# Order of the expert stage, job-wise weight turns and an earlier flag test in a cross-attention and expert kernel

## What was changed

- The flag is tested directly behind the main path on ScalarE and VectorE; the output additions stand behind the branch, for both paths. TensorE tests it behind its last product, as before.
- The weights are repeated 32 times by VectorE (`w_rep`, in the room of `k_sb`), and each job's are turned by one 128 x 128 transpose in place of eight narrow matmuls. Jobs 0 and 1 are repeated and scaled one by one, the others in pairs, between the down products.
- `turn_hidden(4)` and `turn_hidden(7)` move between down products; the turns of jobs 5 and 3 move behind gate and up of job 7; the logits of the last tile move ahead of the turn of job 2.
- The first SiLU and its table load move ahead of the copies of job 4; the exponential of the last odd tile moves behind the copies of job 3; gate and up of job 5 are split around the last output projection.
- VectorE: early products in pieces of 2, 1, 1, 1 jobs instead of 3 and 2; the last routing is one piece; `token_weights` and `token_delta` move; the cleaning of the normalised x is one instruction instead of two.

```diff
-TURN_ORDER = (0, 1, 2, 5, 3, 4, 6, 7)
-HIDDEN_ORDER = {0: 1, 1: 1, 2: 1, 5: 2, 6: 3, 3: 4, 4: 4, 7: 5}
-WT_BANKS = (6, 7, 1, 3)
+TURN_ORDER = (0, 1, 2, 5, 3, 6, 4, 7)
+HIDDEN_ORDER = {0: 1, 1: 1, 2: 2, 5: 3, 3: 4, 6: 5, 7: 6, 4: 7}
+WEIGHED_ORDER = (1, 2, 3, 3, 4, 4, 5, 5)
+WT_BANKS = (6, 3, 4, 4, 6, 6, 1, 1)
...
 # ScalarE
+                        if not general and w == 1:
+                            act.wait_ge(q_clean, 3)
+                            queries_spread(slice(2, 3))
                         if w + 1 < windows:
                             keys_saved(w + 1, 1)
...
-                        if tile is not None and odd:
+                        if tile is not None and odd and w < windows - 1:
                             exp_logits(tile)
...
                             early_saved(2 + c, 0)
                             early_saved(2 + c, 1)
+                        if c == 1:
+                            if tile is not None:
+                                exp_logits(tile)
+                            nc.scalar.activation(warm[:], ident[0:1, 0:1], ACT.Silu)
+                            silu_early(slice(0, FIRST))
...
-                for j in range(FIRST - 1):
-                    hidden_turned(j)
                 tokens_turned(NT - 1)
-                hidden_turned(2)
-                hidden_turned(5)
+                hidden_turned(0)
                 exp_logits(NT - 1)
                 nc.scalar.activation(warm[:], ident[0:1, 0:1], ACT.Silu)
                 silu_late(7)
-                for j in (3, 4, 6, 7):
+                for j in TURN_ORDER[1:]:
                     hidden_turned(j)
-                act.wait_ge(s.y_psum, 1)
-                nc.scalar.copy(y_half, PS[OWN:OWN + S, DOWN_BANK, 0:H]).then_inc(s.y_half, 1)
             run(main, False)
             act.wait_ge(flag_ready, 1)
             flag = act.value_load(flag_i[0:1, 0:1])
...
+            act.wait_ge(main.y_psum, 1)
+            nc.scalar.copy(y_half, PS[OWN:OWN + S, DOWN_BANK, 0:H]).then_inc(y_half_ready, 1)
...
 # VectorE
-                hidden_early(slice(0, FIRST))
+                hidden_early(slice(0, 2))
+                dve.wait_ge(s.silu_ready, 2)
+                hidden_shared()
                 token_raw(last)
                 token_delta(last)
                 token_moments(last)
+                hidden_early(slice(2, 3))
                 token_first(last)
                 hidden_late(5)
+                dve.wait_ge(s.silu_ready, 3)
+                hidden_early(slice(3, 4))
+                for stage in range(3):
+                    route(last, stage)
                 hidden_late(6)
-                dve.wait_ge(s.silu_ready, 3)
-                hidden_early(slice(FIRST, EARLY))
-                hidden_shared()
-                route(last, 0)
-                route(last, 1)
-                hidden_late(7)
-                route(last, 2)
                 dve.wait_ge(s.pos_psum, 1)
...
+                repeat_weights(slice(0, 1))
+                repeat_weights(slice(1, 2))
...
+                weigh_hidden(slice(0, 1))
+                weigh_hidden(slice(1, 2))
                 hidden_late(7)
+                repeat_weights(slice(2, 4))
+                hidden_early(slice(4, 5))
+                for i in range(1, JOBS // 2):
+                    weigh_hidden(slice(2 * i, 2 * i + 2))
+                    if i + 1 < JOBS // 2:
+                        repeat_weights(slice(2 * i + 2, 2 * i + 4))
...
 # TensorE
                 gate_up(5, 0)
+                gate_up(5, 1, (0,))
                 project_output(last)
-                gate_up(5, 1)
+                gate_up(5, 1, (1,))
...
                 turn_tokens(last)
-                turn_hidden(2)
-                pe.wait_ge(s.hT_saved, 1)
-                turn_hidden(5)
                 pe.wait_ge(s.xnT_ready, NT)
                 logits(last)
+                turn_hidden(2)
+                pe.wait_ge(s.h_ready, HIDDEN_ORDER[5])
                 gate_up(7, 0)
                 gate_up(7, 1)
-                pe.wait_ge(s.hT_saved, 3)
-                turn_hidden(3)
-                turn_hidden(4)
-                turn_hidden(6)
...
                 positions(range(last))
-                turn_hidden(7)
+                pe.wait_ge(s.hT_saved, 1)
+                turn_hidden(5)
+                pe.wait_ge(s.hT_saved, 2)
+                turn_hidden(3)
                 pe.wait_ge(s.sh_ready, 1)
-                pe.wait_ge(s.hT_saved, 6)
+                pe.wait_ge(s.hT_saved, 3)
                 mm(PS[0:OWN, DOWN_BANK, 0:H], sh_gu[:, 0], sd_sb, start=True, stop=False, skip_group_check=True)
                 positions((last,)).then_inc(s.pos_psum, 1)
-                pe.wait_ge(s.weights_ready, 2)
-                for i in range(JOBS // 2):
-                    for g in range(2):
-                        for e in range(GE):
-                            expert = (2 * i + g) * GE + e
-                            ins = mm(PS[e * FS:(e + 1) * FS, WT_BANKS[i], g * 128:(g + 1) * 128],
-                                     w_halves[:, expert:expert + 1].to_broadcast([128, FS]), ident[:], start=True, stop=True)
+                turn_hidden(6)
...
+                turn_weights(0)
+                pe.wait_ge(s.hT_saved, TURN_ORDER.index(6) + 1)
+                turn_weights(1)
+                down(0)
+                pe.wait_ge(s.hT_saved, TURN_ORDER.index(3) + 1)
+                turn_weights(2, 3)
+                down(1)
+                turn_hidden(4)
+                turn_hidden(7)
+                turn_weights(4, 5)
+                down(2)
+                down(3)
+                turn_weights(6, 7)
+                for j in range(4, JOBS):
+                    ins = down(j)
```

More of the change, by code:

```diff
@@ L57 @@
 JOB_BANKS = ((7, 7), (7, 7), (7, 4), (4, 5), (4, 5), (0, 1), (2, 3), (0, 1))
-TURN_BANKS = (6, 4, 5, 4, 5, 6, 2, 0)
-TURN_ORDER = (0, 1, 2, 5, 3, 4, 6, 7)
-HIDDEN_ORDER = {0: 1, 1: 1, 2: 1, 5: 2, 6: 3, 3: 4, 4: 4, 7: 5}
-WT_BANKS = (6, 7, 1, 3)
+TURN_BANKS = (6, 4, 5, 4, 2, 6, 3, 0)
+TURN_ORDER = (0, 1, 2, 5, 3, 6, 4, 7)
+HIDDEN_ORDER = {0: 1, 1: 1, 2: 2, 5: 3, 3: 4, 6: 5, 7: 6, 4: 7}
+WEIGHED_ORDER = (1, 2, 3, 3, 4, 4, 5, 5)
+WT_BANKS = (6, 3, 4, 4, 6, 6, 1, 1)
 DOWN_BANK = 5
@@ L74, in __init__ @@
         self.piece_in = [one(f"piece_in{i}_") for i in range(SLOTS)]
-        self.out_done = one("out_done")
         self.dve_step = one("dve_step")
@@ L89, in __init__ @@
         self.wT_psum, self.hw_ready = one("wT_psum"), one("hw_ready")
-        self.y_psum, self.y_half, self.y_ready = one("y_psum"), one("y_half"), one("y_ready")
+        self.y_psum = one("y_psum")
 def build(nc, x_in, ctx_in, mask_in, wq_in, wk_in, wv_in, early_in, pack_in, wgu_in, wd_in, out):
@@ L164, in build @@
         ctx_head = room_h[:, 0:HEADS * KH * HEAD].rearrange("p (b k t) -> p b k t", b=HEADS, k=KH)
-        k_sb = sb("k_sb", [128, 2, KH, CW])
+        room_k = sb("room_k", [128, max(2 * KH * CW, JOBS * 128)])
+        k_sb = room_k[:, 0:2 * KH * CW].rearrange("p (b j t) -> p b j t", b=2, j=KH)
+        w_rep = room_k[:, 0:JOBS * 128].rearrange("p (g e f) -> p g e f", g=JOBS, e=GE)
         room_v = sb("room_v", [128, max(2 * CH * NH * VW, JOBS * SUB * 128)])
@@ L203, in build @@
         wsum = sb("wsum", [S, 1])
-        w_halves = sb("w_halves", [128, E // 2])
         w_slots = sb("w_slots", [128, SLOTS - 1, PIECE])
@@ L220, in build @@
         mean_psum, gate_ready = sem("mean_psum"), sem("gate_ready")
+        y_half_ready, y_own_ready, y_ready, out_done = sem("y_half_ready"), sem("y_own_ready"), sem("y_ready"), sem("out_done")
         main, redo = Signals(sem, ""), Signals(sem, "_g")
@@ L298, in _ @@
                 load_piece(sp, s, p, KH * B - HEADS)
-            sp.wait_ge(s.y_ready, 1)
-            sp.dma_start(out, y_sb).then_inc(s.out_done, 16)
-            sp.wait_ge(s.out_done, 16)
+            sp.wait_ge(y_ready, 1)
+            sp.dma_start(out, y_sb).then_inc(out_done, 16)
+            sp.wait_ge(out_done, 16)
         @block.gpsimd
@@ L344, in general @@
                 s = redo
-                pool.wait_ge(main.out_done, 16)
+                pool.wait_ge(main.y_psum, 1)
                 set_ones()
@@ L498, in side @@
                             sum_head(1, 0)
-                        if not general and w == 1:
-                            act.wait_ge(q_clean, 3)
-                            queries_spread(slice(2, 3))
                         if not general and 0 < w < windows - 1:
@@ L545, in run @@
                         side(w, c)
-                silu_early(slice(0, FIRST))
                 nc.scalar.activation(sh_gu[:, 0], sh_gu[:, 0], ACT.Silu).then_inc(s.silu_ready, 1)
@@ L569, in _ @@
             with act.If(flag != 0):
-                act.wait_ge(main.out_done, 16)
+                act.wait_ge(main.y_psum, 1)
                 run(redo, True)
-                act.wait_ge(redo.out_done, 16)
+                act.wait_ge(redo.y_psum, 1)
+            act.wait_ge(main.y_psum, 1)
```

(89 more changed lines are left out.)

3 lines of the change are left out of this document (removed).

## The computation

```python
x = x + attention(layernorm(x), ctx)      # 8 x 56 tokens, 1500 keys, 16 heads of 16, LayerNorm of the output
x = x + ffn(layernorm(x))
# ffn, per token:
scores   = sigmoid(x @ gate_w)                       # 64 experts
topk_ids = best 6 within the best 4 of 8 groups of (scores + bias)
topk_w   = 2.5 * scores[topk_ids] / sum(scores[topk_ids])
valid    = position of the token in its expert's queue < CAP   # queue over all 448 tokens
y        = sum over chosen experts of topk_w * valid * (silu(x @ w_gate[e]) * (x @ w_up[e])) @ w_down[e]
y       += (silu(x @ ws_gate) * (x @ ws_up)) @ ws_down          # shared expert
```

## Baseline

| what | value |
|---|---|
| median of 3 runs | 147.72 us (147.62 to 148.04) |
| the profiled execution, its time | 147.7 us |
| the profiled execution, its span on the slowest core | 145.1 us |
| spans of the 8 cores | 144.6 to 145.1 us |
| TensorE busy | 133.7 us, 92% |
| VectorE busy | 87.7 us, 60% |
| ScalarE busy | 79.2 us, 55% |
| GpSimd busy | 10.7 us, 7% |

### One profiled run, no edit

How to read it: one execution, slowest core, us unless ns; L and a number is a source line. 1 busy time by engine, 2 the same in 40 slices (tenths; PEclk the granted TensorE clock), 3 DMA queues, 4 the chain that set the end, 5 groups by cost and what they waited for, 6 DMA issues and landing times.

```text
span 145.1 us, 4218 instructions; the slowest of 8 cores (144.6 to 145.1 us)
## 1 busy us (share of the span) xinstructions
PE 133.7 (92%) x1748; PEld 88.4 (61%) x1748; DVE 87.7 (60%) x294; ACT 79.2 (55%) x133; POOL 10.7 (7%) x24
## 2 busy tenths in 40 slices
PE   5999998998999989999999999999989897989980
PEld 5985666765767756756666556575544345566640
DVE  1564882899364981689872068677248879855010
ACT  4005959359776679667567648665534848610010
POOL 7204000000000210000310000011000011000000
PEclk9999999999999999999999999999999999999998
DMA  4799999999999999999999100059999999700000
GB/s 107 202 298 318 299 349 304 334 317 328 329 322 309 347 312 327 322 307 314 294 318 304 61 5 2 5 125 325 268 269 324 350 319 315 311 15 7 0 5 27
DMA packets 7455, 34.07 MB, mean 235 GB/s; under 512 B 878, under 2 KB 3350, under 8 KB 5766
## 3 DMA queue, kind: packets, MB, share of 16 engines
q1 hardware_dynamic: 7142, 33.45, 73.2%
q10 hardware_dynamic: 288, 0.28, 0.8%
HBM read 33.67 MB, written 0.06 MB: 233 GB/s over the span
## 4 chain that ended last, share of the span: by engine, by line
PE 76%; DVE 11%; ACT 6%; issue 3%; POOL 1%; POOLq 0%; ACTq 0%; DVEq 0%
PE PS L975 14%; PE PS L894 12%; PE PS L883 10%; PE PS L911 9%; PE PS L1184 7%; PE PS L929 6%; PE PS L987 4%; PE PS L938 2%; PE PS L1014 2%; PE PS L1034 2%; ACT p_sb L417 2%; PE PS L982 1%; PE PS L960 1%; PE PS L1173 1%; DVE rden L657 1%
## 5 line engine op out<-in xcount | busy, mean ns | idle before, releaser
L417 ACT ACTIVATE p_sb<-PS,sc_bias,sc_scale 125x896 f32<-125x896 f32 (+1 forms) x24 | 26.3, 1096 | 17.9 <-PE PS L911 17.9
L642 DVE TENSOR_SCALAR p_sb<-p_sb 125x896 f32<-125x896 f32 (+1 forms) x24 | 15.0, 624 | 24.5 <-ACT p_sb L417 24.4
L894 PE MATMUL PS<-wv_raw,ctx_tail 128*125 128x256 f32 (+1 forms) x96 | 25.2, 396 | 0.0
L975 PE MATMUL PS<-w_slots,ownT 128*64 128x384 f32 x112 | 20.5, 496 | 0.8 <-ACT room_q L455 0.5
L883 PE MATMUL PS<-ctx_tail,wk_raw 128*128 128x376 f32 x56 | 20.6, 491 | 0.0
L894 PEld LDWEIGHTS PS<-wv_raw,ctx_tail 128*125 128x125 f32 (+1 forms) x96 | 16.7, 187 | 4.0 <-ACT k_sb L398 0.6
L911 PE MATMUL PS<-q_bd,k_sb 32*125 32x112 f32 (+1 forms) x384 | 16.9, 290 | 1.3 <-ACT k_sb L398 1.1
L929 PEld LDWEIGHTS PS<-p_sb,room_v 125*32 125x32 f32 (+1 forms) x768 | 10.9, 109 | 9.9 <-issue 8.1
L392 ACT ACTIVATE room_h<-room_h 128x1124 f32<-128x1124 f32 x14 | 15.9, 1137 | 0.0
L314 POOL TENSOR_TENSOR rstd<-var_eps,neg_half 112x1 f32<-112x1 f32 (+1 forms) x10 | 7.2, 722 | 109.7 <-DVE var_eps L606 109.7
L911 PEld LDWEIGHTS PS<-q_bd,k_sb 32*125 32x125 f32 (+1 forms) x384 | 12.7, 183 | 3.9 <-ACT k_sb L398 1.4
(11 more groups left out here) (148 smaller groups left out, 150.8 us busy)
## 6 DMA issues: line engine op xcount, KB each, us to landing
w_slots<-in_wgu SPq DMA_DIRECT2D x7, 1536.0 KB, 12.4
room_h<-in_ctx SPq DMA_DIRECT2D x8, 1124.0 KB, 10.6
w_slots<-in_wd SPq DMA_DIRECT2D x4, 1536.0 KB, 17.3
ctx_tail<-in_ctx SPq DMA_DIRECT2D x7, 376.0 KB, 8.5
room_h<-in_wgu SPq DMA_DIRECT2D x1, 1536.0 KB, 7.9
pack<-in_pack SPq DMA_DIRECT2D x1, 1168.5 KB, 17.1
ctx_tail<-in_ctx SPq DMA_DIRECT2D x2, 188.0 KB, 6.2
x_sb<-in_x SPq DMA_DIRECT2D x1, 336.0 KB, 7.3
```

The costliest lines, as they stand in the source:

```text
L417: nc.scalar.activation(p_sb[0:r, n % 2].rearrange("p (g x) -> p g x", g=NG4), PS[0:r, S_BANK:S_BANK + GR, 0:KH * PAIR], ACT.Exp, bias=sc_b ...
L642: nc.vector.tensor_scalar(p, p, EXP_MIN, EXP_MAX, ALU.max, ALU.min).then_inc(s.p_ready, 1)
L894: ins = mm(PS[0:rows[c], K_BANK[half], c % 2 * H:(c % 2 + 1) * H], ctx_tail[:, w % TAILS, k, keys], wv_raw[:, k], start=(k == 0), stop=(k ...
L975: ins = mm(PS[half * OWN:(half + 1) * OWN, JOB_BANKS[j][u], 0:JW], ownT[:, k], weights[:, half, u, k], start=(k == 0), stop=(k == KH - 1))
```

## Expected

The prediction took the end to be bound by a chain through three engines: pick minus 2.4, given back plus 1.7, net minus 0.7; flag tests minus 0.3, small window waits minus 0.3. Sum minus 1.3: 146.4 us, from 145.4 to 147.4.

## Timing with the edit

Run time went down by 2.7%.

| what | before | after |
|---|---|---|
| median time | 147.69 us (147.62 to 148.04) | 143.80 us (143.76 to 143.98) |
| ratio | | 0.9733, 95% interval 0.9718 to 0.9747 |
| span of the slowest core | 145.1 us | 141.9 us |
| TensorE busy | 133.7 us, 92% | 133.7 us, 94% |

The account below looks back on a forecast made before the run.

Parts of the forecast that it names:

- 0.3 us for the flag tests: End of the program: two of three flag tests pass in idle time, estimated minus 0.3 if a branch ends the span.
- 0.8 for all waits in the windows: Attention windows: 0.5 us for TensorE's wait for a saved gate, plus an estimated 0.3 off small waits.
- a gain of 0.2 for the last stage itself: Behind the last window: pick minus 2.4, later work plus 1.7, net minus 0.7 including the 0.5 window wait.
- the 0.5 us wait in the last window: TensorE's wait for a job's saved gate; taken off because the last logits' exponential now stands behind those copies.
- The end of the routing: Routing of the last tile: last pick, done at 127.09, would be done near 124.7, minus 2.4 us.
- its terms for that, 0.5, 0.5 and 0.52: Ahead of the last exponential: saved-gate wait 0.5, one early VectorE job fewer about 0.5, a turn of 0.52 no longer ahead.
- The 0.5 us between the exponential and the pick: Routing of the last tile on VectorE: one product of about 0.5 us leaves its middle.
- From the pick to the last product: Expert stage at the end: 15.3 us reckoned where it was 13.6, plus 1.7 given back.
- the opening one: Kernel's end: a chain of logits, VectorE routing, TensorE weight turns, scaling, then down products without a gap, untouched at 10.58 us.
- The turned weights: TensorE, last stage: 64 narrow matmuls (1.95 us) become eight turns of about 0.17 us, 1.4 in sum, minus 0.6.
- The waits for VectorE: Down products: TensorE waits about 1.0 us before the first and 0.7 before the second for wider weights and scaling.
- The other side that the prediction named: Slower case: routing only 0.5 us earlier behind queued turns and copies, VectorE waits stay: plus 1.2, 148.9 us; slower 0.07.

## Afterwards

### Why the prediction was wrong

**Main cause of the measured outcome.** Two gains that have nothing to do with the routing, 2.15 and 2.07 us, make up the 3.9 us, of which the rebuilt last stage gives 0.43 back. The flag tests of ScalarE and VectorE stood behind the output additions and kept the program alive after the output had left: from the issue of the output to the end of the time it was 5.98 us and is 3.83 us, and the kernel before with these tests alone moved ahead took 146.14 us where it took 148.25. The other gain is TensorE's waits in the attention windows: that stretch lost 2.07 us, and the kernel before with the edits inside the attention windows alone took 146.28 us. The rebuilt expert stage at the end, which the prediction argued from, costs time.

**The steps that failed.** The forecast was 1.3 us faster, and the kernel became 3.9 us faster. It counted 0.3 us for the flag tests (measured 2.15), 0.8 for all waits in the windows (2.07), and a gain of 0.2 for the last stage itself (a loss of 0.43). The first two steps put the time outside the forecast; the third erred the other way and hid 0.6 us of it. That the kernel came out faster, as forecast, owes little to the part that was argued at length: of it only the 0.5 us wait in the last window is in the gain.

**The flag tests: priced at 0.3, measured 2.15.** The prediction gave 0.3 us, on the condition that a branch and not the output's transfer ends the span. No row measured the tests, and none shows them: the profile doesn't count branches as busy. What showed was a tail of 3.4 us in the span and 2.6 us more in the time. With the tests ahead, 1.9 + 1.9 us remain. The instruction queue's packets move with the tests. On its second queue one packet falls behind 139 us with both tests ahead, three with either behind and five with both behind; four, two and, on most cores, none fall in the 8 us ahead of that. The Trainium skill (Runtime: NRT & Kernel Launch, Instruction fetch mechanics) says that a taken branch whose target is not in the two pages of instructions that an engine holds must wait for a DMA fetch of the target page. The packet counts agree with that. That the fetch itself is the 2.15 us is argued from the counts, not shown by a run.

**The windows: priced at 0.5 for one wait and 0.3 for all others, measured 2.07 with all waits.** The list of TensorE's waits before named 0.7 us for saved keys, 0.5 for a saved gate, 0.4 and 0.2 for attention outputs and 0.3 for an output projection's reader in the windows. The first fell to 0.3 and the others went, about 1.8 us by the list; the prediction counted one of them in full. The rest of them, 1.3 us, it put into an estimate of 0.3 and gave no row or reason for it. Before, TensorE is busy for 29.79 of the 31 us from 24 to 55 us, so little room is left to make a lost 0.4 us up again. That the waits count in full is read from the sum, 1.8 of 2.07 us; no single wait was removed alone. Five kernels that were run later and have these edits confirm the direction, with 1.3 to 2.0 us by the median core.

**The end of the routing: right step, wrong worth.** The last pick was to come 2.4 us earlier, 0.5 of it by the window wait and 1.9 in the stage itself; counted from the last attention product it came 1.5 us earlier. The excess is in the prediction's own sum. It had the last logits' exponential 1.9 us earlier, but its terms for that, 0.5, 0.5 and 0.52, add up to 1.5. Without the window wait they are 1.0, and from the last attention product to that exponential it measured 9.36 us instead of 10.43. The 0.5 us between the exponential and the pick came true. From the pick to the last product 15.3 us were expected and 15.6 were measured (13.6 before). Together the stage was to gain about 0.2 us and lost 0.43.

The step behind this that failed is the opening one, that the end is a chain through three engines: a faster routing does not shorten it. TensorE was busy for 26.93 of the 28.82 us from the last attention product to the last down product. Turns that had stood ahead of the pick had to be done behind it, 0.55 + 0.88 us of them, so what the routing gained came back as 13.0 us of products with turns between them where there had been a block of 10.58. The changed kernel with this stage put back as it was needs 28.59 us for it instead of 29.25.

**The turned weights: minus 0.6 expected, minus 0.1 measured.** Eight turns at 0.17 us each were to replace 1.95 us of narrow matmuls. In groups of one and two they take 1.83 us, 0.30 for one alone and 0.38 to 0.44 for a pair. The 0.17 came from a row of three, 0.52 us long; no group of that size is left here.

**The waits for VectorE: right in kind, smaller.** 1.0 us was expected ahead of the first product and 0.7 ahead of the second. The gaps that the rows name are 0.28 + 0.33 + 0.28, 0.9 in sum, ahead of the first, and 0.19 ahead of the second. The terms that the prediction gave for the way from the pick to the last product, minus 0.6 for the turned weights, plus 1.0 for turns between products, plus 1.0 and 0.7 for the waits, add up to plus 2.1, or 1.6 with the wait of 0.49 us that was there before taken off; it used 1.7. The other side that the prediction named, 1.2 us slower by a routing only 0.5 us earlier and these waits, had the sign of this stage right, but the routing came 1.5 us earlier and the loss was 0.43 us.

### What to carry to other kernels

Before a chain of waits is trusted, compare the busy time of the bounding engine in that stage with its length: where it is 26.9 of 28.8 us, only work taken away or gaps closed count, and bringing a side engine's result earlier moves work about. Sum the bounding engine's own waits and don't discount the removed ones without a reason (here 1.8 us by the list, 2.07 in the stretch). And price the end of the program from the issue of the output to the end of the device time, not of the span: control flow that stands behind the last work has no busy row, but here cost 2.15 us, and it can stand where the engine is idle anyway (8.1 us on ScalarE ahead of its last copy, 4.4 us on VectorE ahead of its additions).

### What the hardware showed that was not expected

- The span doesn't hold all of the end. With both flag tests behind the output the stretch in the span was 3.25 to 3.44 us in one kernel and 4.3 to 4.8 in two others, and with ScalarE's alone 2.25 to 2.6, while the stretch to the end of the time was 5.9 to 6.1 in all four (5.98, 5.86, 6.12 and 5.94).
- Two flag tests behind the output cost no more than ScalarE's alone (5.86 and 5.94 us to the end, the latter in one execution).
- The last stage, with waits between TensorE, VectorE and ScalarE, takes the same time to 0.03 us on all eight cores within each kernel; what differs between cores is what lies ahead of it. So a 0.65 us cost could be read from traces where two ratios, 0.9723 and 0.9733, could not tell it.
